# Attention between two layer norms: exponentials per head and batch with row sums on ScalarE, attention by pairs of batches

**Profile.** The page is one execution under the profiler, slowest core; times in us unless marked ns, Lnnn a source line. Parts: engine busy times, 40 slices in busy tenths (PEclk is TensorE's granted clock), DMA queues, the critical chain, the costliest instruction groups (busy, mean ns, idle before and its releaser), DMA issues.

```text
span 85.8 us, 1560 instructions; the slowest of 8 cores (83.9 to 85.8 us)
## 1 busy us (share of the span) xinstructions
PE 75.3 (88%) x570; PEld 65.0 (76%) x570; DVE 56.8 (66%) x171; ACT 52.5 (61%) x135; POOL 21.6 (25%) x43
## 2 busy tenths in 40 slices
PE   2968997959987998999999999999999969999900
PEld 1313556845977998989979989999999959999800
DVE  2009984999499699992285565676566675775670
ACT  2401238249573741566797959776977758877730
POOL 6505199800000028060005050000000398200030
PEclk9999999999999999999999999999999999999995
DMA  0969993000000000000000000000000002200001
GB/s 0 160 222 273 273 243 152 8 0 4 0 0 0 0 8 0 0 0 0 0 4 0 0 0 8 0 0 0 0 0 0 8 0 92 92 0 0 0 25 37
DMA packets 1884, 3.44 MB, mean 40 GB/s; under 512 B 339, under 2 KB 1494, under 8 KB 1750
## 3 DMA queue, kind: packets, MB, share of 16 engines
q1 hardware_dynamic: 1590, 3.03, 13.1%
q10 hardware_dynamic: 288, 0.33, 1.1%
HBM read 2.84 MB, written 0.52 MB: 39 GB/s over the span
## 4 chain that ended last, share of the span: by engine, by line
PE 48%; DVE 25%; ACT 11%; DMA 6%; POOL 5%; issue 2%
PE ps L574 12%; PE ps L641 10%; DMA X<-x_in 6%; PE ps L471 4%; POOL rstd L302 3%; ACT tanh_c L399 3%; DVE stats L731 3%; PE ps L587 3%; DVE prob L786 3%; DVE rmax L784 3%; PE ps L593 3%; PE ps L588 3%; ACT prob L375 2%; PE ps L559 2%; DVE xn L755 2%; PE ps L551 2%
## 5 line engine op out<-in xcount | busy, mean ns | idle before, releaser
L574 PE MATMUL ps<-H,W_lstm 128*128 128x128 f32 (+2 forms) x116 | 18.2, 301 | 0.8 <-DVE H L846 0.8
L574 PEld LDWEIGHTS ps<-H,W_lstm 128*128 128x128 f32 x116 | 15.9, 191 | 1.5 <-DVE H L846 1.0
L641 PE MATMUL ps<-h,W_lstm 128*128 128x128 f32 (+2 forms) x96 | 15.4, 304 | 0.0
L641 PEld LDWEIGHTS ps<-h,W_lstm 128*128 128x128 f32 x96 | 13.5, 191 | 0.3
L399 ACT ACTIVATE tanh_c<-cell 128x256 f32<-128x256 f32 (+2 forms) x22 | 7.9, 357 | 6.9 <-DVE cell L838 4.2
L302 POOL TENSOR_TENSOR rstd<-veps,minus_half 128x2 f32<-128x2 f32 x8 | 5.9, 758 | 23.2 <-DVE veps L744 23.2
L393 ACT ACTIVATE gate_i<-ps,half_bias 128x256 f32<-128x256 f32 (+2 forms) x22 | 8.9, 407 | 2.4 <-PE ps L641 1.3
L393 ACT ACTIVATE gate_o<-ps,half_bias 128x256 f32<-128x256 f32 (+2 forms) x22 | 9.3, 421 | 0.0
L393 ACT ACTIVATE gate_g<-ps,bias 128x256 f32<-128x256 f32 (+2 forms) x22 | 9.0, 409 | 0.0
L653 PE MATMUL ps<-warm_bf 128*128 128x512 bf16 x20 | 6.7, 492 | 2.2 <-DVE ones L859 1.6
L339 POOL TENSOR_SCALAR prob<-H 128x128 f32<-128x128 f32 x7 | 2.3, 324 | 25.4 <-DVE H L846 25.4
(11 more groups left out here) (97 smaller groups left out, 148.2 us busy)
## 6 DMA issues: line engine op xcount, KB each, us to landing
W_lstm<-WihT_in SPq DMA_DIRECT2D x1, 1024.0 KB, 8.0
W_lstm<-WhhT_in SPq DMA_DIRECT2D x1, 768.0 KB, 10.3
out<-prob SPq DMA_DIRECT2D x2, 192.0 KB, 1.9
X<-x_in SPq DMA_DIRECT2D x1, 256.0 KB, 6.2
wqkv<-W_qkv_in ACTq DMA_DIRECT2D x1, 192.0 KB, 6.0
X<-x_in ACTq DMA_DIRECT2D x1, 128.0 KB, 5.7
X<-x_in SPq DMA_DIRECT2D x1, 128.0 KB, 5.5
adj_both<-adj_in SPq DMA_DIRECT2D x1, 128.0 KB, 5.8
```

The source lines that it names most:

```text
L574: l = mm(as_tokens(gate_sums_of(it, gate), it), W_lstm[:, 0, it.p - 1, gate * P:(gate + 1) * P], tokens(it), start=True, stop=it.first)
L641: mm(gate_sums_of(it, gate), W_lstm[:, 1, it.p - 1, gate * P:(gate + 1) * P], before(h2, it), start=False, stop=True).then_inc(gate_sums, 1)
```

**Starting point.**

| quantity | value |
|---|---|
| time, median of 3 runs | 87.92 us (87.43 to 88.52) |
| time of the profiled execution | 87.89 us |
| its span on the slowest core | 85.8 us (83.9 to 85.8 over the cores) |
| TensorE (PE) busy | 75.3 us (88%) |
| VectorE (DVE) busy | 56.8 us (66%) |
| ScalarE (ACT) busy | 52.5 us (61%) |
| GpSimd (POOL) busy | 21.6 us (25%) |
| chain that ended last | PE 48%, DVE 25%, ACT 11%, DMA 6%, POOL 5%, issue 2% |
| granted TensorE clock of the slowest core | 0.990 |

**Computes.**

```python
h = jnp.maximum(_layernorm(x, axis=-1), 0.0)      # x: 64 batches, 128 tokens, 128 features
x = x + _L0_gnn_ref(h, W, adj)                    # attention, 4 heads of 32, masked by adj
h = jnp.maximum(_layernorm(x, axis=-1), 0.0)
x = x + _L1_gnn_ref(h, adj, Wg0, bg0, Wg1, bg1, Wih, Whh, bih, bhh)

def _L0_gnn_ref(h, W, adj):
    q, k, v = ...                                 # h @ W, split into 3 x 4 heads x 32
    mask = jnp.where(adj == 0, -jnp.inf, 0.0)
    scores = jnp.einsum('bhid,bhjd->bhij', q, k) / np.sqrt(HEAD_DIM) + mask
    attn = jax.nn.softmax(scores, axis=-1)
    out = jnp.einsum('bhij,bhjd->bhid', attn, v)

def _L1_gnn_ref(...):
    h = jax.nn.relu(jnp.einsum('ts,bsh->bth', adj, x @ Wg0 + bg0))
    h = jax.nn.relu(jnp.einsum('ts,bsh->bth', adj, h @ Wg1 + bg1))
    # then, for p = 1, 2, 3, 4: an LSTM of p steps over windows of p tokens,
    # whose last state replaces the last token of each window
```

**Change tried.** The scores get their sign turned (Q is scaled by minus one over the square root of 32 as it is read, and the mask is plus 1e30), VectorE takes the row minimum, and ScalarE takes the exponential straight from PSUM, one instruction of 128 columns for each head and batch with that row's minimum as its bias, and writes the row sum beside it. Nothing is subtracted on VectorE any more, and V has no columns of ones. A half is now a pair of batches with all four heads. V is the stationary operand of 32 columns, so the four heads write four groups of 32 rows of one bank; the result comes out transposed, is copied to SBUF by ScalarE and transposed back by TensorE. The scores of both groups are made ahead of any transposing. The order of the work changes on all engines: Q, K of group 1 and two of the four copies of the transposed probabilities are read by VectorE, the low part of group 1's input, the bias work and all of the second norm's scale and shift go to GpSimd, and ScalarE normalizes the second time, so that the adjacency matrix is used unscaled.

```diff
...
-            return T[:, half * HALF:(half + 1) * HALF]
+        def pair_at(half):
+            return slice(half * PB, (half + 1) * PB)
+
+        def pair_banks(g, half):
+            return ps[:, S0[g] + 2 * half:S0[g] + 2 * half + 2, :].rearrange("p k (c n) -> p (k c) n", n=N)
+
+        def oT_bank(g, half):
+            return ps[:, S0[g] + 2 * half, 0:PB * N]
+
+        def att_bank(g, half):
+            return ps[:, S0[g] + 2 * half + 1, 0:PB * D]
...
+            def scale_and_shift(g, half):
+
+                n = 2 * g + half + 1
+                at = pair_at(half)
+                pool.wait_ge(var_ready[1], n)
+                g_.tensor_scalar(veps[:, 1, g, at], mv[:, 1, g, at, 1], LN_EPS, 1.0, ALU.add, ALU.mult)\
+                    .then_inc(veps_ready[1], 1)
+                g_.tensor_scalar(neg_mean[:, g, at], mv[:, 1, g, at, 0], -1.0, 1.0, ALU.mult, ALU.mult)\
+                    .then_inc(neg_mean_ready, 1)
+                rsqrt(1, g, half)
+                pool.wait_ge(neg_mean_ready, n)
+                pool.wait_ge(rstd_ready[1], n)
+                g_.tensor_tensor(shift_2[:, g, at], neg_mean[:, g, at], rstd[:, 1, g, at], ALU.mult)\
+                    .then_inc(shift_2_ready, 1)
...
+            split_w(0)
+            pool.wait_ge(hT_ready, 2)
+            g_.tensor_tensor(hT_lo[1][:], hT[1][:], hT_hi[1][:].bitcast(F32), ALU.subtract).then_inc(hT_lo_ready, 1)
...
+            split_w(1)
...
+                act.wait_ge(rmin_ready, 2 * g + half + 1)
+                for c in range(bank * 2 * PB, (bank + 1) * 2 * PB):
+                    l = a_.activation(prob[g][:, half, c, :], pair_banks(g, half)[:, c, :], ACT.Exp,
+                                      bias=rmin[g][:, half, c:c + 1], scale=-1.0,
+                                      accum_out=row_sum[g][:, half, c:c + 1])
+                l.then_inc(exp_ready, 1)
...
+                act.wait_ge(shift_2_ready, 2 * g + half + 1)
+                for b in pair(half):
+                    l = a_.activation(hn2[g][:, b, :], X[:, g * GB + b, :], ACT.Relu, bias=shift_2[:, g, b:b + 1],
+                                      scale=rstd[:, 1, g, b:b + 1])
+                l.then_inc(hn2_ready, 1)
...
             read_v(0)
-            exp(0, 0)
-            read_q(1)
-            read_k(1)
+            exp(0, 0, 0)
             read_v(1)
-            exp(0, 1)
-            read_probT(0, 0)
-            read_probT(0, 1)
-            exp(1, 0)
-            exp(1, 1)
+            exp(0, 0, 1)
+            exp(0, 1, 0)
+            exp(0, 1, 1)
+            exp(1, 0, 0)
+            exp(1, 0, 1)
+            read_oT(0, 0)
+            exp(1, 1, 0)
+            exp(1, 1, 1)
+            read_oT(0, 1)
             read_probT(1, 0)
+            normalize_2(0, 0)
             read_probT(1, 1)
+            read_oT(1, 0)
+            normalize_2(0, 1)
+            read_oT(1, 1)
 
             for stage in (graph_u1, graph_h1, graph_u2, graph_H):
                 for half in range(2):
                     stage(0, half)
+                if stage is graph_h1:
+                    normalize_2(1, 0)
+                if stage is graph_u2:
+                    normalize_2(1, 1)
...
             def scores(g):
-                for b in range(GB):
-                    at = slice(b * N, (b + 1) * N)
+
+                for swap in range(2):
+                    if swap:
+                        pe.wait_ge(banks_turned, g + 1)
+                    for n in range(PB):
+                        for k in range(2):
+                            for half in range(2):
+                                h = 2 * k + (half ^ swap)
+                                rows = slice(h * HD, (h + 1) * HD)
+                                at = slice((half * PB + n) * N, (half * PB + n + 1) * N)
+                                l = mm(pair_banks(g, half)[:, h * PB + n, :], qT[g][rows, at], kT[g][rows, at],
+                                       start=False, stop=swap == 1 and n == PB - 1)
+                    l.then_inc(scores_done if swap else banks_turned, 1)
+
+            def transpose_prob(g, half):
+                for bank in range(2):
+                    pe.wait_ge(exp_ready, 4 * g + 2 * half + bank + 1)
+                    for c in range(bank * 2 * PB, (bank + 1) * 2 * PB):
+                        l = nc.tensor.transpose(pair_banks(g, half)[:, c, :], prob[g][:, half, c, :], ident[:])
+                l.then_inc(probT_done, 1)
+
+            def attend(g, half):
+
+                pe.wait_ge(probT_ready[g][half], 1)
+                for n, b in enumerate(pair(half)):
                     for h in range(HEADS):
-                        rows = slice(h * HD, (h + 1) * HD)
-                        l = mm(ps[:, S0[g] + h, at], qT[g][rows, at], kT[g][rows, at], start=False, stop=b == GB - 1)
-                l.then_inc(scores_done, 1)
-
-            def transpose_prob(g, half):
-                pe.wait_ge(exp_ready, 2 * g + half + 1)
-                for h in heads_of(half):
-                    l = transposed(ps[:, S0[g] + h, :], prob[g][:, h, :].rearrange("p (b n) -> p b n", b=GB))
-                l.then_inc(probT_done, 1)
-
-            def attend(g, half):
-
-                pe.wait_ge(probT_ready, 2 * g + half + 1)
-                for h in heads_of(half):
-                    for b in range(GB):
-                        c = (b * HEADS + h) * VC
-                        l = mm(ps[:, S0[g] + h, b * PV:(b + 1) * PV], probT[g][:, h, b * N:(b + 1) * N],
-                               v_ext[g][:, c:c + PV], start=True, stop=True)
-                l.then_inc(att_done, 1)
+                        l = mm(oT_bank(g, half)[h * HD:(h + 1) * HD, n * N:(n + 1) * N],
+                               v_sb[g][:, b * D + h * HD:b * D + (h + 1) * HD], probT[g][:, half, h * PB + n, :],
+                               start=True, stop=True)
+                l.then_inc(oT_done, 1)
+
+            def attend_back(g, half):
+
+                pe.wait_ge(oT_ready, 2 * g + half + 1)
+                for n, b in enumerate(pair(half)):
+                    l = nc.tensor.transpose(att_bank(g, half)[:, n * D:(n + 1) * D], oT[g][:, b * N:(b + 1) * N],
+                                            ident[:])
+                l.then_inc(o_done, 1)
...
-            put_mask(0, 0)
-            put_mask(0, 1)
+            for bank in range(HEADS):
+                put_mask(0, bank)
             pe.wait_ge(wqk_ready, 1)
             project(0)
             norm_T(1)
@@ -674,23 +742,29 @@
             scores(0)
             pe.wait_ge(sums_ready, 1)
             value(0)
+            value(1)
             project(1)
             pe.wait_ge(v_ready, 1)
-            value(1)
+            put_mask(1, 3)
+            pe.wait_ge(v_ready, 2)
+            put_mask(1, 0)
+            pe.wait_ge(q_ready, 2)
+            put_mask(1, 1)
+            pe.wait_ge(k_ready, 2)
+            put_mask(1, 2)
+            scores(1)
             transpose_prob(0, 0)
-            pe.wait_ge(q_ready, 2)
-            put_mask(1, 0)
-            pe.wait_ge(k_ready, 2)
-            pe.wait_ge(v_ready, 2)
-            put_mask(1, 1)
-            scores(1)
             transpose_prob(0, 1)
             attend(0, 0)
+            attend_back(0, 0)
+            attend(0, 1)
             transpose_prob(1, 0)
-            attend(0, 1)
+            attend_back(0, 1)
+            attend(1, 0)
             transpose_prob(1, 1)
-            attend(1, 0)
+            attend_back(1, 0)
             attend(1, 1)
+            attend_back(1, 1)
...
+            def row_min(g, half):
+
+                dve.wait_ge(scores_done, g + 1)
+                v_.tensor_reduce(rmin[g][:, half], pair_banks(g, half), AX_X, ALU.min).then_inc(rmin_ready, 1)
+
+            def read_q():
+                dve.wait_ge(q_done, 2)
+                v_.tensor_scalar(qT[1][:], ps[:, PRE_Q, :], -SCALE, None, ALU.mult).then_inc(q_ready, 1)
+
+            def read_k():
+                dve.wait_ge(k_done, 2)
+                v_.tensor_copy(kT[1][:], ps[:, PRE_K, :]).then_inc(k_ready, 1)
+
+            def read_probT(g, half):
+                dve.wait_ge(probT_done, 2 * g + half + 1)
+                v_.tensor_copy(probT[g][:, half], pair_banks(g, half)).then_inc(probT_ready[g][half], 1)
...
-                av = ps[:, b:b + HALF, 0:GB * PV].rearrange("p h (b c) -> p h b c", b=GB)
-                r = half_of(rec[g], half)
-                dve.wait_ge(att_done, n)
-                v_.reciprocal(r, av[:, :, :, HD]).then_inc(rec_ready, 1)
+                dve.wait_ge(exp_ready, 2 * n)
+                v_.reciprocal(rec[g][:, half], row_sum[g][:, half]).then_inc(rec_ready, 1)
+                dve.wait_ge(o_done, n)
                 dve.wait_ge(rec_ready, n)
-                v_.tensor_tensor(att[g].rearrange("p b h d -> p h b d")[:, half * HALF:(half + 1) * HALF],
-                                 av[:, :, :, 0:HD], r.unsqueeze(3).to_broadcast([P, HALF, GB, HD]), ALU.mult)\
```

(124 more changed lines are left out.)

32 lines of the change are left out of this document (5 added, 27 removed).

**Estimate beforehand.** A chain across engines through group 1's attention was taken as the bound. Walking its new order put both halves' graph products near 36.3 instead of 34.98 us, about +1.4 us, so 89.3 us, range 87.4 to 91.6.

**After the run.** The edit cost 2.7% of the run time.

The kernel after takes 90.02 us (median of 4 runs, 89.93 to 92.55) against 87.79 us before: a ratio of 1.027, with a 95% interval of 1.017 to 1.038: slower beyond the noise, while it stays open whether by more than 2%. A fifth execution took 91.15 us. The profiled execution took 89.93 us, with a span of 88.1 us on its slowest core. TensorE is busy 75.1 us, VectorE 51.0 (56.8 before), ScalarE 60.5 (52.5 before), GpSimd 23.8. Some executions of these kernels, of the one before too (91.57 and 91.86 us), had a core 2 to 5 us longer than most; the ratios are taken without them.

A forecast was written before the change was run, and what follows sets the result against it.

The forecast's parts named there:

- Group 1's scores earlier by 0.9 us: Attention: group 1's scores, after V of both groups and Q and K on VectorE, end near 21.7 us, 0.9 us earlier.
- The links of group 1 in TensorE's program order: Attention's end: group 1's queued products, transposes and copies run from 26.5 to 34.7 us; first graph product near 35.4.
- Row sums: ScalarE's exponentials in the attention: a half of eight costs 2.0 us by spacing, estimated 2.5 with the row sum.
- A later stage that is otherwise unchanged: Graph layers onward: nothing else changes there, so the attention's delay of about 1.4 us moves the end by as much.
- The strongest way to the other side, a kernel of 86.7 us: Attention: column groups side by side, free row sums, attends of 0.3 us, no queue; graph layers start at 33.3 us.

**Why the kernel became slower, and where the prediction was right and wrong.**

The main cause is a fall of TensorE's clock together with the row sums on ScalarE, and not the queue of added links that the prediction had counted. All times here are counted on each core from its first scores, as medians over the eight cores. "With fillers" is the kernel after with 32 matmuls that nobody reads put on TensorE between its attention instructions; the last column has the fillers and exponentials without row sums.

| us from the first scores | before | after | with fillers | fillers, no row sums |
|---|---|---|---|---|
| first graph product | 19.63 | 21.34 | 21.30 | 20.30 |
| first product with a graph layer's weights, group 0 | 21.11 | 23.05 | 22.38 | 21.39 |
| first product with the second graph layer's weights | 23.48 | 26.62 | 25.18 | 24.18 |
| last instruction | 71.99 | 75.22 | 73.78 | 72.74 |

The end moved by 3.2 us. Of this, 1.4 us is the clock: with the fillers, and nothing else changed, it stayed up and the cores ended at 73.78 us. Another 1.04 us are the accumulator reads behind each of the 32 exponentials: left out as well, they bring the cores to 72.74 us. The remaining 0.7 us are 0.3 us of added links in the attention and 0.4 us in the graph layers of group 0, where a normalization on ScalarE stands ahead of a copy; these two are read from the traces, and no run took them apart.

The time of the kernel moved by less than the chain, from 87.79 to 90.02 us. It belongs to the slowest core, and in the traced executions the slowest core before had its first scores at 13.81 us, that after at 12.90, so 0.9 us of the 3.2 don't show in it. The fillers brought it to 89.24 us, and the four executions with the row sums left out as well, 87.92 to 92.18 us, have their two lowest, 87.92 and 88.38, at the 88.05 us of the kernel before on the same chip.

Why the clock fell: the change took TensorE's work in the attention from 7.6 to 2.6 us for the products with V, added 1.8 us for transposing the result back, and put waits between what is left. On the slowest core TensorE was busy 0.63, 1.41, 1.08, 1.02 and 1.08 us of five stretches of 2 us, without one wait over 1.5 us, and then had 0.61 and 0.54 of its full rate for the next two, 1.2 GHz for most of them. Before the change it was busy 1.4 to 2.0 us of each such stretch on the slowest core, at full clock, and with the fillers 1.5 to 2.0 us, at full clock again. The Trainium skill, in TensorE: Matmul & The Clock Gate, section "A second HAM failure mode: psum-queue depth-cycling", describes another kernel, in bf16 with 512 columns, whose clock keeps switching between the two levels because TensorE pauses briefly and often between groups of matmuls. This case's trace, in fp32 with 128 columns, agrees, with no pause over 1.5 us and a clock of 0.54 behind them.

Point by point:

- **The outcome was called: 89.3 us, in a range of 87.4 to 91.6, and 90.02 was measured.** It forecast 1.4 us more, and 2.2 were measured; slower by over 2% had 0.45 and within 2% had 0.43, and the interval of the ratio, 1.017 to 1.038, doesn't decide between them. That the number is so near is in part luck: the chain that it walked lost 3.2 us, of which the clock's 1.4 and the graph layers' 0.4 weren't counted, and in the traced executions the later input of the slowest core before hid 0.9.
- **Group 1's scores earlier by 0.9 us: right.** The forecast was of their end. They begin 1.3 us earlier (6.38 instead of 7.65 us after the first) and last longer (1.54 instead of 1.17 us), so they end 0.9 us earlier. Nothing of it reaches the end: VectorE spends it on two minima and two copies of 1.2 us, as forecast.
- **The links of group 1 in TensorE's program order: right in size, not in what holds them.** The walk added up the products, transposes and copies of group 1 as they queue on TensorE, and put the end of the attention at a first graph product 21.6 us after the first scores (35.4 less 13.8); it came at 21.34. It had both halves' graph products done 1.3 us later than before, and where the clock stayed up the product with the layer's weights behind them came 1.3 us later (22.38 instead of 21.11). Products of 0.7 us took 0.64, copies of 1.1 us took 1.0 to 1.1. But it took the queue on TensorE for the limit; with the second transposes moved up the queue was gone, and the graph product came only 0.3 us earlier, because ScalarE's copies and the wait for GpSimd's shift stood there. Without row sums that product came only 0.3 us later than before: nearly all of the 1.3 us were the sums, and the walk had put all of ScalarE's exponentials, with the wait for GpSimd, at 0.7 us.
- **Row sums: mis-sized.** The estimate was 2.5 us for a half of eight. They came 0.345 us apart, 2.8 us a half, and the accumulator reads were worth 1.04 us of the chain. The Trainium skill, in ScalarE: Activation LUTs, section "Rules for kernel authors", gives about 0.3 us for an instruction and 0.83 ns for each element; for 128 elements that makes an estimate of 0.41 us. This is the length of one exponential here (mean 0.413 us), while without sums the exponentials start 0.26 us apart, so that neighbours overlap.
- **"A later stage that is otherwise unchanged": this step failed.** The instructions of the graph layers are nearly the same, but they ran at half the clock on four of eight cores, and within the attention it fell on three others: 1.4 us that no term of the sum stood for. The profile before showed a granted clock of 0.990 and TensorE busy 88% of the span; that the change would thin it out was in the forecast itself, which put a half's products at 0.7 us where two halves had taken 3.71, and wasn't followed to the clock. Without the fall there is also a rest of 0.4 us: from the first product with the first layer's weights to that with the second's it is 2.8 us instead of 2.4, as ScalarE's normalization of group 1 stands between.
- **The strongest way to the other side, a kernel of 86.7 us, did not open.** (Its own start of the graph layers, 33.3 instead of 34.3 us, takes 1.0 us off and gives 86.9.) It wanted products of 0.3 us and free row sums. The products took 0.64 us, and without any sums the cores still ended 0.7 us later than before.

**What to carry to other kernels.**

When a change takes work from a TensorE that is nearly full and leaves waits in its place, ask what clock the next dense stage will get, and price that stage at both levels: here the stretch from the first graph product to the second layer's weights took 3.9 us on the core that kept its clock and 5.3 us on one whose clock fell. One long ScalarE instruction that becomes eight short ones is paid for by their spacing, not by their columns, and a row sum beside each adds a second instruction; compare this with the pass on VectorE that it replaces, on the engine that has the time. Count from a milestone on each core, not from the start of the span, where the arrival of the input differs by more than what is looked for.

**What the runs showed that was not expected.**

- An exponential of 128 columns with a row sum is two records, the second 0.25 us long on average (0.18 to 0.31). From start to start it is 0.345 us where it reads PSUM and has a bias of its own, and 0.29 us where it reads SBUF without one; without the sum it is 0.26 and 0.20 us. So a sum costs about 0.09 us each time.
- The short exponentials with sums cost more in the old order alone (77.52 against 71.99 us from the first scores, 5.5 us) than the whole change with its new order (75.22). 2.6 us of it are two longer halves in the chain; the other 3 us or so go with a clock at half in the attention, where ScalarE's longer halves left TensorE waiting 2.3 to 2.4 us at a time.
- The fall of the clock hits different stages on different cores of one execution of one program, and reached a core in the attention where it cost less: with the transposes moved up, a core whose eight transposes took 1.94 instead of 1.09 us still ended at 73.4 us.
- Four column groups of 32 do run side by side: sixteen matmul records of 128 columns, two for each of eight products, took 0.65 us, 0.04 us a record, where records of the same 128 columns on all rows took 0.13 us each (eight in 1.05 us). That is 0.08 us a product, where the eight products of before (16 records in 1.93 us) took 0.24 us each.
